# Writing out the loop over the batches on all five engines of a batched low-rank kernel

**Trace summary.** The page is one execution under the profiler, slowest core; times in us unless marked ns, Lnnn a source line. Parts: engine busy times, 40 slices in busy tenths (PEclk is TensorE's granted clock), DMA queues, the critical chain, the costliest instruction groups (busy, mean ns, idle before and its releaser), DMA issues.

```text
span 1474.2 us, 30979 instructions
## 1 busy us (share of the span) xinstructions
PE 1402.7 (95%) x11136; PEld 1375.6 (93%) x11136; DVE 1346.2 (91%) x1746; ACT 767.4 (52%) x883; POOL 56.4 (4%) x70
## 2 busy tenths in 40 slices
PE   3999999999999999999999999999999999999992
PEld 3999999999899999999899999999999999999991
DVE  6899999999899999999899998999989999999772
ACT  3445555555455555555545654555545555555541
POOL 0000000000000000000000000000000000000001
PEclk7999999999999999999999999999999999999995
DMA  6767769897698875998769986899868897698836
GB/s 230 255 228 243 268 230 294 262 291 268 194 299 266 288 264 198 291 264 288 249 209 298 260 280 234 271 266 279 277 219 267 278 278 257 224 288 246 252 119 128
DMA packets 109512, 372.37 MB, mean 253 GB/s; under 512 B 12064, under 2 KB 21280, under 8 KB 109344
## 3 DMA queue, kind: packets, MB, share of 16 engines
q1 hardware_dynamic: 100128, 336.64, 66.0%
q0 software_dynamic: 9216, 33.56, 13.3%
HBM read 303.04 MB, written 67.11 MB: 251 GB/s over the span
## 4 chain that ended last, share of the span: by engine, by line
PE 69%; DVE 16%; issue 7%; DMA 3%; ACT 1%; DVEq 0%; SPq 0%; POOL 0%; POOLq 0%; ACTq 0%
PE tb L767 43%; PE tb L773 21%; DVE w_lo L491 4%; DMA outT<-y 3%; DVE w_raw L488 3%; DVE y_lo L491 2%; PE bx L720 2%; DVE form_lo L491 2%; PE ta L733 2%; DVE y L491 1%; DVE t_parts L491 1%; DVE x_raw L488 1%; DVE b_parts L491 0%; ACT w_hi L305 0%; DVE y L488 0%
## 5 line engine op out<-in xcount | busy, mean ns | idle before, releaser
L767 PE MATMUL tb<-form_hi,w_hi 128*128 128x256 f32 x3584 | 887.4, 285 | 30.7 <-ACT w_hi L305 11.4
L767 PE MATMUL tb<-form_lo,w_hi 128*128 128x256 f32 x3584 | 885.9, 284 | 0.0
L305 ACT ACTIVATE w_hi<-w_raw 128x1024 fp32r<-128x1024 f32 x448 | 475.1, 1060 | 556.3 <-PE tb L767 454.1
L767 PEld LDWEIGHTS tb<-form_hi,w_hi 128*128 128x128 f32 x3584 | 692.9, 193 | 38.2 <-issue 22.2
L767 PEld LDWEIGHTS tb<-form_lo,w_hi 128*128 128x128 f32 x3584 | 693.2, 193 | 5.1
L491 DVE TENSOR_TENSOR w_lo<-w_raw,w_hi 128x1024 fp32r<-128x1024 f32 x448 | 545.3, 1217 | 26.8 <-ACT w_hi L305 22.5
L773 PE MATMUL tb<-form_hi,w_lo 128*128 128x256 f32 x3584 | 505.6, 284 | 5.6 <-DVE w_lo L491 5.5
L773 PEld LDWEIGHTS tb<-form_hi,w_lo 128*128 128x128 f32 x3584 | 463.5, 192 | 7.2 <-DVE w_lo L491 6.7
L488 DVE TENSOR_TENSOR w_raw<-w_raw 128x1024 f32<-128x1024 f32 x256 | 311.7, 1218 | 0.0
L491 DVE TENSOR_TENSOR form_lo<-x_raw,form_hi 128x1024 fp32r<-128x1024 f32 x110 | 132.6, 1217 | 5.3 <-ACT form_hi L305 5.3
L305 ACT ACTIVATE form_hi<-x_raw 128x1024 fp32r<-128x1024 f32 x112 | 116.9, 1044 | 12.7 <-DMA x_raw<-xT 6.3
(11 more groups left out here) (40 smaller groups left out, 372.2 us busy)
## 6 DMA issues: line engine op xcount, KB each, us to landing
w_raw<-wT SPq DMA_DIRECT2D x448, 512.0 KB, 5.0
x_raw<-xT SPq DMA_DIRECT2D x110, 512.0 KB, 5.8
outT<-y SPq DMA_DIRECT2D x64, 512.0 KB, 6.5
outT<-y POOLq DMA_DIRECT2D x56, 512.0 KB, 8.1
a_raw<-aT SPq DMA_DIRECT2D x56, 128.0 KB, 4.5
outT<-q POOLq DMA_DIRECT2D x6, 512.0 KB, 11.3
y<-xT SPq DMA_DIRECT2D x2, 512.0 KB, 9.4
b_raw<-bT SPq DMA_DIRECT2D x8, 128.0 KB, 7.5
```

The costliest lines, as they stand in the source:

```text
L305: return nc.scalar.activation(out, in_, COPY)
L767: last = nc.tensor.matmul(out, w_hi[u % 2][:, k * P:(k + 1) * P], x[:, k * HALF_TOK:(k + 1) * HALF_TOK], start=k == 0 and n == 0, stop=False)
```

**Starting point.**

- time, median of 3 runs: 1477.97 us
- profiled execution: 1475.76 us, span 1474.2 us
- TensorE busy (matmul): 1402.7 us, 95%
- VectorE busy: 1346.2 us, 91%
- ScalarE busy: 767.4 us, 52%
- GpSimd busy: 56.4 us, 4%
- DMA: 372.37 MB, mean 253 GB/s
- instructions: 30979

**Task.**

```python
def reference(x, ids, weight, A, B):     # x (8, 512, 2048), ids (8,)
    w = weight[ids]                      # weight (8, 2048, 2048)
    x = x + einsum('bsi,boi->bso', x, w)
    Bx = einsum('bni,bri->bnr', x, B[ids])      # rank 16
    return x + einsum('bnr,bor->bno', Bx, A[ids])
```

**Change tried.** The helper that runs the rows no longer opens a loop on the engine. It calls the row's function eight times with Python integers, so that the program of SyncE, ScalarE, VectorE and TensorE holds eight rows one behind the other, with constants in every wait and no branch. GpSimd's loop over the batches is written out in the same way. The work of a row, its order and its buffers stay as they are.

```diff
-        def all_rows(eng, row):
-            row(0, False, True)
-            with eng.Fori(1, BATCH - 1) as b:
-                row(b, True, True)
-            row(BATCH - 1, True, False)
+        def all_rows(row):
+            for b in range(BATCH):
+                row(b, b > 0, b < BATCH - 1)
...
-            all_rows(sp, row)
+            all_rows(row)
...
-            all_rows(act, row)
+            all_rows(row)
...
-            with pool.Fori(1, BATCH) as b:
+            for b in range(BATCH - 1):
                 for j in range(OT):
-                    add_out(b - 1, j)
+                    add_out(b, j)
...
-            all_rows(dve, row)
+            all_rows(row)
...
-            all_rows(pe, row)
+            all_rows(row)
```

**After the run.** Run time went down by 1.1%.

The kernel after takes 1462.43 us (median of four runs, 1459.83 to 1466.74 us); the kernel before, run beside it, takes 1478.18 us. The ratio is 0.9893, with a 95% interval of 0.9863 to 0.9922: faster by 15.75 us, by that interval between about 11.5 and 20.2 us. The profiled execution of the kernel after took 1461.47 us, its span is 1459.8 us.

A forecast was written before the change was run, and what follows sets the result against it. TensorE was taken to set the pace. Removing its pauses (12.6 us) and the slow work behind them (8.5 us) takes 21.1 us off 1478.0 us, giving 1456.9 us; expected 1457 us, between 1451 and 1466 us.

The forecast's parts named there:

- The main cause: At returns of the loop over rows 1 to 6, TensorE stands still, then runs slowly; removing both saves 21.1 us.
- The pauses: TensorE's five waits at the loop's returns, two on issue and three on VectorE's eviction: 12.6 us in all, 2.5 us each.
- each engine jumps back five times: The loop covers rows 1 to 6, so every engine was taken to make five returns.
- The clock: Behind each pause TensorE's products run slowly at a lower granted clock: about 1.7 us per return, 8.5 us for five.
- the sum: At the five returns, 12.6 us of pauses plus 8.5 us of slow work, 21.1 us, all on TensorE's path.
- a row's end without a jump: Read at the step from row 6 to row 7: costs under a microsecond in place of about 4.2 us.
- VectorE has little spare time: In a row shortened by 4.2 us, VectorE's 7 us of slack almost vanishes, and a wait for it may reappear.
- The way to the other side: Longer straight program makes engines wait for instructions in mid-row, 16 x 2.5 = 40 us, giving 1497 us; slower had chance 0.05.

**Why the prediction was right on the side and the range, and 5.4 us too optimistic.**

The forecast was 1457 us, between 1451 and 1466 us, and faster; 1462.4 us were measured.

The main cause was named rightly. TensorE, whose work sets the time, stood for 2.2 to 2.8 us at each of the loop's five returns and behind four of them ran at its lower clock (granted 0.50), and writing its rows out ends both: it made the kernel faster by 15.75 us, 1462.4 against 1478.2 us. With TensorE alone left in its loop and everything else written out the kernel took 1476.9 us, no gain; with all loops kept and only a hint of the coming branch in TensorE's loop it took 1464.1 us, 13.0 us less than the kernel before beside it. So the cost is not a taken branch as such, not the arithmetic on the loop's register and not the wait for VectorE that the profile names at three of the returns. It goes with a load of TensorE's instructions: each of the five pauses holds one of 16 KB, begun 2.8 to 3.2 us ahead of the row's first product in the kernel before and 2.7 to 3.0 us with TensorE alone left in its loop, and with the hint, where the last such load to land ahead of that product begins 6.4 to 8.8 us ahead of it, the pauses are gone while the jumps are still taken. TensorE's branch there takes 3.37 to 3.89 us in the kernel before and 0.34 to 0.39 us with the hint. The reading that TensorE waits there for the instructions at the jump's target is drawn from these times; which instructions a load holds the traces do not show.

The pauses: 12.6 us were counted, and none of them is left in the trace after. (That each engine jumps back five times is not so for GpSimd, whose loop has seven turns; nothing in TensorE's waits hangs on it.)

The clock: 8.5 us were counted, from sixteen products that take 3.49 and 3.78 us in place of 1.92 us behind two of the pauses, taken for all five. The other three, with what follows the third pause, in the chain of the kernel before (start us, us, what):

```profile
553.86 3.63 PE tb L767 x16
...
732.06 3.78 PE tb L767 x16
735.84 1.71 PE tb L773 x8
737.55 2.19 PE tb L767 x16
739.74 0.96 PE tb L773 x8
...
910.21 2.18 PE tb L767 x16
...
1086.21 3.70 PE tb L767 x16
```

Behind the fourth pause the sixteen take 2.18 us, and the granted clock there is 1.00: 0.3 us in place of 1.7 us. Behind the third the clock stays at its lower level (0.50) until 738.1 us, so that the next eight products are slow too (1.71 us in place of 0.96 us), and about 3.0 us are lost. Over all five, the time lost at the row ends (20.9 us, below) less the pauses leaves 8.3 us. The term had the right size, but partly by luck: one return cost far less than was taken for it, and another about as much more.

The step that failed is the sum. The prediction itself priced a row's end without a jump at just under a microsecond, from the one place where it read rows following without a branch, and then took off the full 21.1 us (pauses and slow work) as if such an end cost nothing. Measured from low-rank product to low-rank product, three units apart, the five row ends took 68.6 us, against 5 x 9.55 us in mid-row, 20.9 us over; after the change they take 51.4 us and are still 3.7 us over. At each, TensorE waits 0.4 to 0.8 us for VectorE's low part of y; behind a pause that part had been ready. So the returns gave 17.2 us. The rest of the rows gave back another 1.8 us, 0.3 us in a row, of which 0.8 us is a longer wait for VectorE's parts of the low-rank result and the remainder stays open. Had its own price of 0.86 us been left standing at each of the five row ends (4.3 us), the forecast would have been 1461.2 us.

That VectorE has little spare time was foreseen as a qualification, and it is what remains at the row ends. A tempting further explanation is not borne out by the times: after the change VectorE waits 23.9 us for stores of the output, against 14.2 us before, and in the two traces the stretch of low-rank products is 3.2 us longer. With that store issued ahead of the loads of x, those waits vanish, and both kernels gain: 1472.2 us with the loops, 1457.1 us without, a difference of 15.1 us, about as large as with the store behind the loads (15.75 us). The store is a cost of its own, 5.3 and 5.6 us; that it took a part of this change's gain does not show in the times, though both differences are uncertain by 4 us and more, so that 3 us cannot be excluded.

The way to the other side, a longer straight program that starves the engines of instructions in mid-row at 1497 us, did not happen: the waits of TensorE's products and of VectorE after the change have no line on issue.

Not settled: with TensorE alone written out the kernel took 1468.5 us, though with the hint alone it took 1464.1 us. The difference goes with VectorE's waits for the store (34.5 us against 18.4 us), and with the store issued ahead of the loads of x the kernel with TensorE alone written out takes 1460.0 us; why the store lands later in the one than in the other, with the same program on SyncE, stays open.

**What to carry to other kernels.**

If the engine that sets the time runs a long loop, look in its timeline for an idle stretch on issue just behind the last instruction of the body, and for slow matmuls behind that; write that engine's rows out, or hint the branch, which here brought most of the gain without the longer program. The other engines' loops may stay at first: writing them out brought nothing while the main engine kept its loop, and about 3 us of 15 once it no longer stood. When a pause is priced for removal, subtract what the place costs where there is no pause, since another engine may use the pause to catch up, as VectorE did here.

**What the runs showed that had not been expected.**

- A single hint at the top of TensorE's loop ended five pauses of 2.2 to 2.8 us and brought 13.0 us, with every jump still taken.
- VectorE's own return is mostly short (0.3 to 0.7 us on issue in the kernel before) but once took 1.2 us, in the kernel with the hint, and once 1.8 us, in the kernel with TensorE alone written out and the store of the output ahead of the loads of x.
- A 512 KB store that was issued right behind two loads took 9.3 us to land, 6.6 us when it was issued ahead of them, and its place was worth 5.3 us after the change and 5.6 us before it (1462.4 to 1457.1 us, and 1477.8 to 1472.2 us). It steadied the kernel with loops too: ten runs lay within 2.8 us, against 12.1 us for thirteen with the store behind the loads.
- The granted clock fell behind four of the five pauses of the kernel before, the one of 2.2 us among them, and stayed at 1.00 behind one of 2.4 us that ended at 910 us. With the store issued first it stayed at 1.00 behind one of 2.6 us.
